# Two looked-up doubles in place of three, a later turn of two doubles, and joins by accumulated transposes

## The edit

Doubles 0 and 1 are looked up in chunk 0, and double 2 is gathered and transposed as the others. In chunk 0 the batches begin after slot 20 in place of 12 and come every 2.25 slots in place of 2.5. In chunks 1 to 3 doubles 5 and 6 are turned after slot 6 of their own chunk in place of slot 90 of the chunk before, and doubles 3 and 4 after slot 90 in place of 86. A join takes 8 transposes of 128x128 that accumulate in place of 32 matmuls with 32 columns of weights. `ring_free` is rewritten for the new count of looked-up doubles.

```diff
--- before.py
+++ after.py
@@ -25,8 +25,8 @@
 
 
 
-LOOKED_UP = 3
-LOOKED_FIELDS = (1, 9, 12, 20, 22, 25)
+LOOKED_UP = 2
+LOOKED_FIELDS = (1, 9, 12, 20)
 TABLE_ROWS = 1000
 FIELDS = LOOKED_FIELDS + tuple(f for f in range(NUM_FIELDS) if f not in LOOKED_FIELDS)
 
@@ -87,7 +87,8 @@
 REDUCE_HOLD = 1
 
 
-TURNS_EARLY = {86: 3, 90: 5}
+TURNS_EARLY = {90: 3}
+TURNS = {6: 5}
 
 
 SQUARE = 32
@@ -97,7 +98,7 @@
 LAYERS = (10, 21, 25, 38)
 
 
-FIRST_BATCH_FROM, FIRST_BATCH_EVERY = 12, 2.5
+FIRST_BATCH_FROM, FIRST_BATCH_EVERY = 20, 2.25
 BATCH_FROM, BATCH_EVERY = 12, 2.3
 
 
@@ -238,6 +239,8 @@
                 steps.append(("squares", i + 1, SQUARES_EARLY[which]))
             if i + 1 < NCHUNKS and which in TURNS_EARLY:
                 steps.append(("turn", i + 1, (TURNS_EARLY[which], 2)))
+            if i > 0 and which in TURNS:
+                steps.append(("turn", i, (TURNS[which], 2)))
             if i > 0 and which in LAYERS:
                 first = 2 * LAYERS.index(which)
                 steps += [("layer", i - 1, k) for k in range(first, min(first + 2, NOUTS))]
@@ -721,13 +724,13 @@
 
             def ring_free(kind, i, which):
 
-                use = RING_USE[kind, i, which] - RING
-                if use < 0:
+                use = RING_USE[kind, i, which]
+                if LOOKED_UP <= use < LOOKED_UP + RING:
+
+                    pe.wait_ge(s_folded_out, use % RING + 1)
+                if use < RING:
                     return
-                if use < LOOKED_UP:
-
-                    pe.wait_ge(s_folded_out, use + 1)
-                kind, i, which = RING_USES[use]
+                kind, i, which = RING_USES[use - RING]
                 if kind == "slot":
                     pe.wait_ge(s_prod, i * NSLOTS + which + 1)
                 elif kind == "batch":
@@ -796,10 +799,8 @@
                 pe.wait_ge(s_reduced, 2 * BATCHES_TO[i + 1])
                 for half in range(HALVES):
                     for t in range(CHUNKS[i][1]):
-                        for col in range(0, P, QUARTER):
-                            last = nc.tensor.matmul(sums[col:col + QUARTER, half, t * P:(t + 1) * P],
-                                                    batch_sums[:, t, half, col:col + QUARTER], ident[:],
-                                                    start=False, stop=t == CHUNKS[i][1] - 1, tile_position=(0, col))
+                        last = nc.tensor.matmul(sums[:, half, t * P:(t + 1) * P], batch_sums[:, t, half, :], ident[:],
+                                                is_transpose=True, start=False, stop=t == CHUNKS[i][1] - 1)
                 last.then_inc(s_joined, 1)
 
             def sum_quad(i, quad):
```

## The computation

```python
e = jnp.stack([tbl_0[ids[:, 0]], ..., tbl_31[ids[:, 31]]], axis=1)   # 2048 x 32 x 64
rows, cols = np.triu_indices(32, k=1)
pij = jnp.einsum('bpe,dpe,bpd->bp', e[:, rows, :], L0_rec_kernel, e[:, cols, :])
z = pij @ L0_rec_W.T + L0_rec_b                                       # 2048 x 256
h = jnp.concatenate([z, dense_ctx], axis=1)
h = jnp.maximum(h @ W_top1 + b_top1, 0.0)
h = jnp.maximum(h @ W_top2 + b_top2, 0.0)
return h @ W_top3
```

## Baseline

| | |
|---|---|
| median time | 781.67 us |
| profiled execution, its own time | 781.3 us |
| span of the profile | 779.5 us |
| granted TensorE clock, mean | 0.996 |
| TensorE matmul busy | 747.5 us (96%) |
| VectorE busy | 645.2 us (83%) |
| ScalarE busy | 535.6 us (69%) |
| GpSimd busy | 465.9 us (60%), nearly all before slice 32 of 40 |

### Its profile

The page is one execution under the profiler, slowest core; times in us unless marked ns, Lnnn a source line. Parts: engine busy times, 40 slices in busy tenths (PEclk is TensorE's granted clock), DMA queues, the critical chain, the costliest instruction groups (busy, mean ns, idle before and its releaser), DMA issues.

```text
span 779.5 us, 29590 instructions
## 1 busy us (share of the span) xinstructions
PE 747.5 (96%) x11668; PEld 268.6 (34%) x11668; DVE 645.2 (83%) x620; ACT 535.6 (69%) x4163; POOL 465.9 (60%) x494
## 2 busy tenths in 40 slices
PE   4989999999699999999999999999999999999998
PEld 1333333333233332333333332333343332333333
DVE  4597989998776769999986769999995859999950
ACT  0105898989533669999922669998940669999942
POOL 6767777777777777777777777777777600000000
PEclk9999999999899999999999999999999999999999
DMA  7951111132124444421243432411444310000000
GB/s 200 324 213 30 28 30 29 42 70 55 28 59 81 83 81 84 84 54 30 57 84 78 85 73 54 96 29 42 84 81 80 73 28 4 3 2 3 3 4 0
DMA packets 115230, 50.03 MB, mean 64 GB/s; under 512 B 85330, under 2 KB 104530, under 8 KB 114580
## 3 DMA queue, kind: packets, MB, share of 16 engines
q1 hardware_dynamic: 96920, 28.86, 15.5%
q0 software_dynamic: 15616, 16.02, 10.6%
q10 hardware_dynamic: 2556, 3.28, 1.4%
HBM read 38.67 MB, written 9.45 MB: 62 GB/s over the span
## 4 chain that ended last, share of the span: by engine, by line
PE 68%; DVE 15%; issue 8%; POOL 6%; DMA 2%; ACT 0%; DVEq 0%; SPq 0%; POOLq 0%
PE bilinear L774 28%; PE sums L817 14%; PE bilinear L860 11%; PE bilinear L788 10%; DVE prod L655 7%; POOL emb_first L489 4%; DVE batch_prod L666 3%; PE bilinear L701 3%; POOL emb L489 3%; DVE prod L652 3%; DMA sums_sb<-looked_ids 1%; PE sums L800 1%; DVE w_comb_sb L635 1%; PE bilinear L746 1%; DVE emb_t L676 1%
## 5 line engine op out<-in xcount | busy, mean ns | idle before, releaser
L584 ACT ACTIVATE batch_prod<-batch_prod 128x64 f32<-128x64 f32 x2048 | 489.7, 245 | 36.9 <-DVE batch_prod L666 36.7
L655 DVE TENSOR_TENSOR prod<-bilinear,emb_t 128x1024 f32<-128x1024 f32 x352 | 415.2, 1214 | 72.8 <-PE bilinear L774 70.2
L489 POOL DMA_INDIRECT emb<-table,ids_sb x360 | 339.8, 944 | 111.8 <-issue 105.8
L584 ACT ACTIVATION_READ_ACCUMULATOR batch_prod<-batch_prod 128x1 f32 x2048 | 391.2, 191 | 0.0
L774 PE MATMUL bilinear<-emb_t,k_sb 64*32 64x512 f32 x5888 | 368.1, 591 | 7.3 <-DVE prod L652 2.9
L817 PE MATMUL sums<-prod,row_sel 64*32 64x512 f32 x2944 | 197.9, 592 | 2.3 <-DVE prod L655 1.8
L774 PEld LDWEIGHTS bilinear<-emb_t,k_sb 64*32 64x32 f32 x5888 | 107.8, 106 | 217.3 <-issue 136.1
L666 DVE TENSOR_TENSOR batch_prod<-bilinear,emb_first 128x1024 f32<-128x1024 f32 x128 | 155.1, 1212 | 12.4 <-PE bilinear L788 11.9
L489 POOL DMA_INDIRECT emb_first<-table,ids_sb x128 | 125.5, 980 | 42.8 <-issue 36.7
L788 PE MATMUL bilinear<-k_sb,emb_t 64*32 64x512 f32 x2048 | 137.6, 592 | 1.5 <-DVE prod L652 1.4
L817 PEld LDWEIGHTS sums<-prod,row_sel 64*32 64x32 f32 x2944 | 57.3, 107 | 102.7 <-issue 91.0
(11 more groups left out here) (34 smaller groups left out, 112.2 us busy)
## 6 DMA issues: line engine op xcount, KB each, us to landing
moved<-emb SPq DMA_DIRECT2D x36, 256.0 KB
emb<-moved SPq DMA_DIRECT2D x144, 64.0 KB, 2.2
emb<-table,ids_sb POOLq DMA_INDIRECT x360
emb_first<-table,ids_sb POOLq DMA_INDIRECT x128
k_sb<-k_slots SPq DMA_DIRECT2D x2, 896.0 KB, 8.0
k_sb<-k_slots SPq DMA_DIRECT2D x1, 1600.0 KB, 17.7
batch_prod<-table ACTq DMA_DIRECT2D x6, 250.0 KB
k_sb<-k_slots SPq DMA_DIRECT2D x1, 1408.0 KB, 13.9
```

What stands on the lines that cost most here:

```text
L489: nc.gpsimd.indirect_dma_start(fields_of(i, j, t)[:, f % 2, :], None, tables[f], bass.IndirectOffsetOnAxis(ap=ids_sb[:, start + t, f:f + 1 ...
L584: last = nc.scalar.activation(products, products, ACT.Copy, accum_out=batch_sums[:, t, half, row + f:row + f + 1])
L655: last = nc.vector.tensor_tensor(prod[:, at:at + 2, 0:n], bilinear[:, bank:bank + 2, 0:n], emb_t[:, j:j + 1, 0:n].to_broadcast([P, 2, n]), ...
```

## Expected

The prediction took TensorE to bound the kernel, and the gathers at the end of chunk 0. From 781.7 it took 1 (slot 11's earlier start, less clock loss), 2.4 (joins) and 0.3 (later turn): 778.0 us, 8 times in 10 between 773.5 and 783.

## On the chip

Faster: a run takes 0.6% less time than it did.

The changed kernel took 776.66 us (median of 4 runs, 775.66 to 776.97) against 781.72 us for the kernel before: 5.1 us less, a ratio of 0.994 with a 95% interval of 0.9925 to 0.9954. The gain is small, 0.6%, and clear of the spread of the runs. The prediction was 778.0 us in a range of 773.5 to 783. The span fell from 779.5 to 774.7 us.

The account below looks back on a forecast made before the run.

Parts of the forecast that it names:

- The shorter look-up gives 8 us at the start: Start of chunk 0: 64 of 192 look-up matmuls go, 8.1 of 24.26 us, so TensorE starts the slots 8 us earlier.
- Eight more gathers move all later ones by 7.6 us: GpSimd, chunk 0 on: gathering double 2 adds 8 issues, 10.0 us, less 2.41 us of waiting; later gathers come 7.6 us later.
- Chunk 0 has slack, so the 8 us are lost in the next wait for a gather, which is the moved turn: Turn of doubles 5 and 6, after slot 6: data land at 220.6, slot 6 ended near 230 before; alone about 8 us gained.
- The data of double 7, back from DRAM in 32x32 squares, set the start of slot 11 of chunk 1, at 239.5: VectorE transpose after slot 8: squares at 237.6, slot 11 at 239.5 for 241.36; gain 2 us, lower clock may take 1.
- The joins, 0.8 us in three places of four: Joins fall from 1.93 us to about 1.15; TensorE sets the pace at three of the four: 2.4 us gained.
- The later turn in chunks 2 and 3, 0.3 us: The turn moved later in chunks 2 and 3 was put at 0.3 us of gain.
- The way to the other side that the prediction named: Double 7 later than 237.6, or half clock after both waits with VectorE backlog through chunk 1: 4 to 6 us lost, 784; slower 0.20.

## Review

### Why the prediction was right in the time and wrong in the path

The forecast was 778.0 us with 773.5 to 783, and 776.66 was measured. The main cause of the gain is the turn of doubles 5 and 6, moved from the end of a chunk six slots into the next: TensorE no longer stands 5.6 us until the gathers of double 6 land, nor runs at a granted clock of 0.53 for the 4 us behind that. Alone in the kernel before, the moved turns (doubles 3 and 4 with them, from slot 86 to 90) took 7.3 us off; put back in the changed kernel, they cost 7.2 (783.89 us). The joins by transposes alone took 3.0 us off. The look-up of two doubles in place of three works against both: with three looked up and all else changed the kernel took 772.09 us, 4.6 less than with two. Sum: 7.3 and 3.0 gained and 4.6 lost is 5.7, near the 5.1 measured; the rest lies in the batches, in what the parts do to each other and in the spread of the runs (the kernel before, timed again beside them, took 781.2 to 781.9 us).

- **The shorter look-up gives 8 us at the start.** Right: it took 16.75 us for 24.26, and the first product came 7.0 us earlier.
- **Eight more gathers move all later ones by 7.6 us (10.0 less a wait of 2.41 us of GpSimd).** Mis-sized: 5.7 to 5.9 us. The first gather of double 7 began at 57.76 for 52.07, and double 6 of chunk 1 landed at 218.9 for 213.0 when its turn stood where it had been. Of the 2.41 us only 2.1 could come back, as 0.30 stands ahead of every gather; that makes 7.9. And the step counted every gather at 1.25 us. From 16 to 30 us nine of the kernel before take 1.25 to 1.48 us busy in place of 0.94, while VectorE writes the one-hot matrices; the shorter look-up ends that at 22 us, and only four fall into it. Five at 0.43 us are the 2.2 us that are missing.
- **Chunk 0 has slack, so the 8 us are lost in the next wait for a gather, which is the moved turn.** This is the step that failed. The next wait was not at the end of chunk 0 but at its beginning: the transposes of doubles 6, 7, 9, 10 and 11 waited 9.4 us in all for their gathers (1.0 in the kernel before), GpSimd giving out a double every 10 us. A stretch at a granted clock of 0.57 followed, from 109 to 113 us, and a second one at 0.67, from 183 to 187 us, behind a wait for ScalarE. When double 15, the last, was transposed, the changed kernel was 2.0 us behind the kernel before. It came to the moved turn at 226.3, more than 7 us after the data, and waited there for nothing. With three doubles looked up and all else changed none of the five waits is there, and the kernel is 4.6 us faster, so the shorter look-up costs that much and is not neutral up to the moved turn, as the step has it. The rows that the prediction read covered the end of chunk 0 and one transpose of its start; a list of when each double is needed against when its gathers land, shifted by the eight new ones, would have shown this.
- **The data of double 7, back from DRAM in 32x32 squares, set the start of slot 11 of chunk 1, at 239.5.** The number came out (239.70), the reason did not. The squares came at 236.4 and VectorE did wait 4.9 us for them, but TensorE was at work until 239.7. With the VectorE transpose of double 7 two slots later the wait halved and the time stayed at 776.2 us. The right number was luck, two errors that cancelled: an arrival of TensorE that was forecast too early and a wait that was taken to bind.
- **The joins, 0.8 us in three places of four.** Right in kind, too small: a join takes 1.04 us for 1.93 (forecast 1.15), 0.89 us less in each of the four, and the new joins alone took 3.0 us off for the 2.4 forecast. The first join counts too: with the new joins alone slot 11 of chunk 1 begins 16.37 us after the start of that join in place of 17.26.
- **The later turn in chunks 2 and 3, 0.3 us.** It fits, though it was not measured alone: between slot 11 of chunk 1 and the layers of chunk 3 the changed kernel gains 2.1 us on the kernel before, of which two joins are 1.8.
- **The later start of the batches in chunk 0.** The prediction has no term for it. With the batches back where they were the changed kernel took 778.07 us, 1.4 more (1.2 by the ratios to the kernel before, whose intervals overlap), as TensorE then waits 13.0 us for the gathers of doubles 6 and 7.

The way to the other side that the prediction named, half clock behind the waits at the moved turn and at double 7, did not come about, as TensorE waited at neither. How near the loss was, the kernel with the turns back at the end of the chunk and the rest of the change kept shows: it took 783.9 us, 0.3% over the kernel before.

The Trainium skill says in "Perfetto Trace Analysis", section "DMA Instruction — SWDGE (GPSIMD)", that the end of such an instruction in the profile is the end of the writing of descriptors and not of the data's arrival. The trace agrees: the last gather of double 6 is busy for 0.94 us and lands 2.37 us after its start, so it is the landing that has to be held against the need.

### What to carry to other kernels

Work taken off one engine by giving it to another that is already issuing back to back is a loan: list for each datum when it lands after the shift and when its reader wants it, from the first reader on, not only at the wait that binds now. Moving the reader a few steps back in a fixed program can be worth more than work removed: here 7.3 us for a changed place and no changed instruction, against 3.0 us for lighter joins. And a change of several parts is to be timed part by part, as one of the four here cost 4.6 us behind a total that looked well.

### What the runs showed of the hardware

A wait of 2.75 us of TensorE for ScalarE was followed by a stretch at a granted clock of 0.67 in the changed kernel (183 to 187 us) and by 1.00 in the kernel with three doubles looked up (181 to 185 us), with the same instructions behind it. What differed ahead of it was not isolated.

A gather costs GpSimd more while VectorE writes the one-hot matrices back to back (L621 before): 1.25 to 1.48 us busy from 16 to 30 us, 1.01 to 1.21 beside the first of them from 9 us on, and 0.94 afterwards. Timeline of the kernel before, VectorE and then GpSimd:

```profile
23.43 6.69 DVE L621 TENSOR_SCALAR prod<-emb_first,rows_sb 128x1024 f32<-128x1024 int32 x8 [0.18 <-PE bilinear L701]
```

```profile
27.97 1.41 POOL L489 DMA_INDIRECT emb_first<-table,ids_sb  x1 [0.30 <-issue]
29.69 1.25 POOL L489 DMA_INDIRECT emb_first<-table,ids_sb  x1 [0.30 <-issue]
31.24 0.94 POOL L489 DMA_INDIRECT emb_first<-table,ids_sb  x1 [0.30 <-issue]
```

In the changed kernel the last of these VectorE operations ends at 22.4 us, and the gathers go from 1.41 to 0.94 us there:

```profile
15.70 6.69 DVE L624 TENSOR_SCALAR prod<-emb_first,rows_sb 128x1024 f32<-128x1024 int32 x8 [0.18 <-PE bilinear L704]
```

```profile
21.09 1.41 POOL L492 DMA_INDIRECT emb_first<-table,ids_sb  x1 [0.30 <-issue]
22.81 0.94 POOL L492 DMA_INDIRECT emb_first<-table,ids_sb  x1 [0.31 <-issue]
```

The border moves with VectorE's work in both traces; no run changed that work alone. The traffic does not explain it: from 31.5 to 46.5 us the DMA engines of the kernel before moved 377 to 431 GB/s and the gathers took 0.94 us; from 16.5 to 28.5 us they moved 131 to 397 GB/s and the gathers took 1.34 to 1.48. The Trainium skill, "SBUF — State Buffer", section "Who interferes with whom", states that VectorE in a two-port mode, which tensor_scalar can enter, and GpSimd contend for one shared pair of ports, and that the later of the two blocks until the other is done. By that rule a gather can wait for the one-hot operation ahead of it; the traces agree with a wait, of about 0.43 us per gather on average over the nine from 16 to 30 us.

A 128x128 fp32 transpose that accumulates into a bank with sums in it costs 0.13 us in a row of eight (1.04 us), and one record each, where the same block by four matmuls of 32 columns took eight records and 0.24 us. The Trainium skill, "PSUM — Partial Sum Buffer", section "The four PSUM rules", says that a transpose of 1- or 2-byte elements never accumulates but overwrites; no run here has one, as all of them use fp32.
